# Skip term on ScalarE, state sum and gate on GpSimd, in a two-layer sequence kernel

## The edit

ScalarE writes the skip term into `YX` in the gap (a copy of `XA` with a scale for each partition, one for each half), ahead of its second part of `c_delta`. GpSimd adds all 16 states of a half, state 0 too, and multiplies the half by `ZS`: half 0 after the add of state 23, half 1 after that of state 31. VectorE writes the one-element column after every scan and gates in the last batch alone. Two waits for the adds of GpSimd stand ahead of the reuse of the ring by the scores and their logarithms.

```diff
+        Z_AT = (NS + NS // 2 - 1, NK - 1)
...
                 if has_c1:
+                    part("c_skip", c1)
                     part("c_delta", c1, 1)
...
# GpSimd, add_state
-                if n_ == 0 or on_pe(k, shared):
-                    return
-                pool.wait_ge(sems["clear_done"], raised("clear_done", c, k + 1))
-                if n_ > 1:
-                    pool.wait_ge(sems["y_sum_done"], raised("y_sum_done", c, pool_adds(k, shared) - 1))
-                g.tensor_tensor(out=YX[:, d, :], in0=YX[:, d, :], in1=HS[:, k % N_H, :], op=ALU.add)\
-                    .then_inc(sems["y_sum_done"], 1)
+                if not on_pe(k, shared):
+                    pool.wait_ge(sems["clear_done"], raised("clear_done", c, max(k + 1, LEAD)))
+                    if n_ == 0:
+                        pool.wait_ge(sems["skip_done"], raised("skip_done", c, d + 1))
+                    else:
+                        pool.wait_ge(sems["y_sum_done"], raised("y_sum_done", c, pool_adds(k, shared) - 1))
+                    g.tensor_tensor(out=YX[:, d, :], in0=YX[:, d, :], in1=HS[:, k % N_H, :], op=ALU.add)\
+                        .then_inc(sems["y_sum_done"], 1)
+                for d in range(ND):
+                    if not shared and k == Z_AT[d]:
+                        pool.wait_ge(sems["y_sum_done"], raised("y_sum_done", c, NS * (d + 1)))
+                        g.tensor_tensor(out=YX[:, d, :], in0=YX[:, d, :], in1=ZS[:, d, :], op=ALU.mult)\
+                            .then_inc(sems["yz_done"], 1)
...
# ScalarE
                 elif what == "a_logs":
                     h = c
+                    if h == 0 and b >= 2:
+                        act.wait_ge(sems["y_sum_done"], raised("y_sum_done", b - 2, NK))
...
+                elif what == "c_skip":
+                    act.wait_ge(sems["xa_done"], raised("xa_done", b, ND))
+                    for d in range(ND):
+                        s.activation(YX[:, d, :], XA[:, d, :], ACT.Copy, scale=dsk[:, d:d + 1])\
+                            .then_inc(sems["skip_done"], 1)
...
# VectorE, gate_z
+                if not shared:
+                    return
...
# VectorE, clear
-                d = k // NS
-                if k % NS == 0:
-                    v.scalar_tensor_tensor(out=YX[:, d, :], in0=XA[:, d, :], scalar=dsk[:, d:d + 1],
-                                           in1=HS[:, k % N_H, :], op0=ALU.mult, op1=ALU.add)\
-                        .then_inc(sems["clear_done"], 1)
-                else:
-                    v.memset(clear_of[:, :], 0.0).then_inc(sems["clear_done"], 1)
+                v.memset(clear_of[:, :], 0.0).then_inc(sems["clear_done"], 1)
...
# VectorE, a_score
+                    if u == 0 and b >= 2:
+                        dve.wait_ge(sems["y_sum_done"], raised("y_sum_done", b - 2, NK - N_H // 2))
```

More of the change, by code:

```diff
@@ L213, in build_layer_stack @@
         NK = ND * NS
-        NY = NS - 1
         LEAD, EXTRA = 2, 0
@@ L244, in build_layer_stack @@
             ("bs_ps_done", 1), ("bs3_done", 1), ("bs3T_ps_done", 1), ("bs3T_done", 1),
-            ("spread_done", NK), ("dA_done", NK), ("scan_done", NK), ("clear_done", NK), ("y_sum_done", ND * NY),
+            ("spread_done", NK), ("dA_done", NK), ("scan_done", NK), ("clear_done", NK), ("y_sum_done", NK), ("skip_done", ND),
             ("yz_done", ND), ("oC_ps_done", 2), ("x2_kept", 1), ("yC_done", 1),
@@ L282, in pool_adds @@
         def pool_adds(k, shared):
-            return sum(n % NS != 0 and not on_pe(n, shared) for n in range(max(k, k // NS * NS + 1) + 1))
+            return sum(not on_pe(n, shared) for n in range(k + 1))
         def pe_adds(k):
@@ L965, in gate_z @@
             def gate_z(c, d, shared):
+                if not shared:
+                    return
                 dve.wait_ge(sems["y_sum_done"], raised("y_sum_done", c, pool_adds(NS * d + NS - 1, shared)))
[L968 to L972, removed]
+                dve.wait_ge(pe_sum_done, pe_adds(NS * d + NS - 1))
+                v.tensor_tensor(out=YX[:, d, :], in0=YX[:, d, :], in1=flat(PS[:, 2 * d:2 * d + 2, :]),
+                                op=ALU.add).then_inc(setup_v, 1)
+                dve.wait_ge(setup_v, 10 + d)
                 v.tensor_tensor(out=YX[:, d, :], in0=YX[:, d, :], in1=ZS[:, d, :], op=ALU.mult)\
```

## The program it belongs to

```python
def step(h, inp):
    dt_t, Bs_t, x_t = inp
    h = h * jnp.exp(-A_exp[None] * dt_t[..., None]) + Bs_t[:, None, :]
    return (h, jnp.sum(h, axis=-1) + D * x_t)       # sum over the states, plus the skip term
...
y = ys.transpose(1, 0, 2) * jax.nn.silu(z)          # the gate
return y @ W_out
```

## The kernel as it stood

| what | value |
|---|---|
| time, median of three runs (lowest to highest) | 1729.79 us (1729.65 to 1729.95) |
| the profiled execution, its own time / its span | 1730.11 us / 1728.4 us |
| TensorE (PE) busy | 1289.6 us, 75% |
| VectorE (DVE) busy | 1377.8 us, 80% |
| ScalarE (ACT) busy | 983.7 us, 57% |
| GpSimd (POOL) busy | 723.9 us, 42% |
| scans on VectorE (L986) | 256, 584.1 us, mean 2282 ns |
| adds of states on GpSimd (L566) | 226, 451.4 us, mean 1998 ns |
| mean granted TensorE clock | 0.861 |

### One profiled run, no edit

The page is one execution under the profiler, slowest core; times in us unless marked ns, Lnnn a source line. Parts: engine busy times, 40 slices in busy tenths (PEclk is TensorE's granted clock), DMA queues, the critical chain, the costliest instruction groups (busy, mean ns, idle before and its releaser), DMA issues.

```text
span 1728.4 us, 15988 instructions
## 1 busy us (share of the span) xinstructions
PE 1289.6 (75%) x5036; PEld 672.6 (39%) x5036; DVE 1377.8 (80%) x2474; ACT 983.7 (57%) x1312; POOL 723.9 (42%) x446
## 2 busy tenths in 40 slices
PE   2289578857898878887888788887888787676533
PEld 1234342335224722473236522472246323551133
DVE  2543889997998799888999799879988899429921
ACT  3534756574666657675657566665757564355302
POOL 2001026713672367425661567236643565243311
PEclk9689869986989889996999699988999699876756
DMA  7000000000000100010000100010000000110001
GB/s 203 13 0 1 0 13 1 0 1 28 9 1 1 39 10 25 1 37 12 25 1 1 48 15 11 1 37 12 24 1 25 12 25 1 36 37 13 12 24 37
DMA packets 53334, 34.13 MB, mean 20 GB/s; under 512 B 7145, under 2 KB 50072, under 8 KB 53248
## 3 DMA queue, kind: packets, MB, share of 16 engines
q1 hardware_dynamic: 49152, 25.05, 5.1%
q0 software_dynamic: 4096, 8.05, 1.6%
HBM read 20.32 MB, written 13.11 MB: 19 GB/s over the span
## 4 chain that ended last, share of the span: by engine, by line
PE 31%; issue 28%; DVE 27%; ACT 10%; POOL 2%; DMA 1%; DVEq 0%; SPq 0%; POOLq 0%; ACTq 0%
PE PS L1272 7%; PE PS L1293 6%; DVE bst L896 4%; DVE wide L986 3%; DVE hidden L1052 3%; PE PS L1336 2%; PE PS L1438 2%; DVE wide L1106 2%; PE PS L1508 2%; PE PS L1256 2%; PE PS L1280 2%; PE PS L1302 2%; PE PS L1495 2%; PE PS L1457 1%; DVE mv L902 1%
## 5 line engine op out<-in xcount | busy, mean ns | idle before, releaser
L986 DVE TENSOR_TENSOR_SCAN wide<-wide,PS 128x1024 f32<-128x1024 f32 x256 | 584.1, 2282 | 11.6 <-ACT wide L693 10.7
L566 POOL TENSOR_TENSOR XS<-XS,wide 128x1024 f32<-128x1024 f32 x226 | 451.4, 1998 | 286.4 <-DVE clear_of L1003 281.5
L1272 PE MATMUL PS<-XT,w1b_s 128*128 128x512 f32 x512 | 314.7, 700 | 0.0
L693 ACT ACTIVATE wide<-DT,nega 128x1024 f32<-128x1024 f32 x256 | 290.0, 1139 | 29.6 <-DVE wide L986 27.8
L728 ACT ACTIVATE hidden<-PS,b_s 128x512 f32<-128x512 f32 x256 | 174.6, 683 | 197.0 <-DVE hidden L1052 149.0
L1293 PE MATMUL PS<-hidden,w2b_s 128*128 128x512 f32 x512 | 269.9, 610 | 4.6 <-DVE hidden L1052 4.6
L1052 DVE TENSOR_TENSOR hidden<-hidden,PS 128x512 f32<-128x512 f32 x256 | 168.8, 666 | 45.7 <-PE PS L1280 43.6
L1302 PE MATMUL PS<-bs3T,sel_bs 48*128 48x512 bf16 x512 | 110.1, 433 | 52.5 <-DVE wide L986 41.3
L1293 PEld LDWEIGHTS PS<-hidden,w2b_s 128*128 128x128 f32 x512 | 96.7, 194 | 129.1 <-issue 115.5
L1280 PE MATMUL PS<-g3T,sel_gate 24*128 24x512 bf16 x128 | 51.4, 402 | 94.1 <-DVE hidden L1052 87.1
L598 POOL TENSOR_TENSOR DT<-DT,hidden 128x1024 f32<-128x1024 f32 x16 | 37.5, 2344 | 184.3 <-DVE DT L1191 126.0
(11 more groups left out here) (194 smaller groups left out, 2197.0 us busy)
## 6 DMA issues: line engine op xcount, KB each, us to landing
X<-_attn_hidden_states_dram SPq DMA_DIRECT2D x8, 512.0 KB, 4.1
XD<-slot_x SPq DMA_DIRECT2D x8, 512.0 KB, 5.0
slot_y<-Y SPq DMA_DIRECT2D x8, 512.0 KB, 3.2
out_dram<-Y SPq DMA_DIRECT2D x7, 512.0 KB, 3.5
w1d_s<-in_L_ffn_W_dram SPq DMA_DIRECT2D x1, 2048.0 KB
w2d_s<-in_L_ffn_W_dram SPq DMA_DIRECT2D x8, 256.0 KB
w1b_s<-in_L_ffn_W_dram SPq DMA_DIRECT2D x1, 1024.0 KB
w2b_s<-in_L_ffn_W_dram SPq DMA_DIRECT2D x8, 128.0 KB
```

The lines of the kernel that those rows point to most:

```text
L566: g.tensor_tensor(out=YX[:, d, :], in0=YX[:, d, :], in1=HS[:, k % N_H, :], op=ALU.add)\
L693: s.activation(dA[:, k % N_A, :], DT[:, d, :], ACT.Exp, scale=nega[:, d, n_:n_ + 1])\
L986: v.tensor_tensor_scan(HS[:, k % N_H, :], dA[:, k % N_A, :], flat(PS[:, bank:bank + 2, :]), 0.0, ALU.mult, ALU.add)\
L1272: m.matmul(PS[:, Z0 + j % 2, :], w1b_s[:, e, f * P:(f + 1) * P], XT1[:, h * CH:(h + 1) * CH], start=True, stop=True).then_inc(sems["z_ps_d ...
```

## Expected

The prediction took VectorE to bound the scan stages: 22 us gained in seven stages plus 1 in the last batch, less 7 in the gaps, made 16, cut to 15 for TensorE's low clock: 1715 us, 1707 to 1724 in 8 of 10.

## On the chip

New time over old: 0.9962, so close to no change.

| | before | after |
|---|---|---|
| time, median of eight runs each (lowest to highest) | 1729.87 us (1729.42 to 1735.26) | 1725.55 us (1722.38 to 1726.18) |
| ratio after to before, 95% interval | | 0.9962 (0.9949 to 0.9975) |
| the profiled execution, its own time / its span | 1730.11 / 1728.4 us | 1726.18 / 1724.3 us |
| VectorE busy | 1377.8 us | 1345.0 us |
| GpSimd busy | 723.9 us | 779.7 us |

VectorE lost 32.8 us of work, and the span became 4.1 us shorter. In the changed kernel the scan is L1002, the experts' multiplication L1062, the feed-forward sums of an earlier batch L1027, GpSimd's add L569 and its gate L574, and ScalarE's skip copy L852.

The account below looks back on a forecast made before the run.

Parts of the forecast that it names:

- the gaps: Between scan stages: ScalarE's copies cost 2.1 us, state 0 gives 1.28 back; eight gaps at 0.8 us, 7 us lost.
- VectorE sets the pace of a scan stage: VectorE is busy 90.3 of a stage's 91 us; work leaving it shortens the stage nearly in full, if TensorE keeps up.
- the skip term at state 16: Inside a scan stage, second half: VectorE loses this 1.28 us operation; in the last batch it alone counts, 1 us.
- the gate after state 24: Inside a scan stage, first half: VectorE loses this 1.94 us operation, lengthened by GpSimd adding beside it; seven stages.
- 8 times 1.28: Between stages: state 0's operation leaves VectorE and gives 1.28 us back in each of eight gaps.
- The gate at the end of a stage: Second half's gate, at a stage's end: given no gain, because VectorE waits for TensorE afterwards.
- The skip copies delay the gap by 2.1 us each: Between stages: two 1.04 us ScalarE copies ahead of the absolute value move everything up to the first scan by 2.1 us.
- GpSimd gains two adds and two multiplications of 2.0 us: Inside a scan stage: 8 us more on GpSimd's 64.7 fits in 88 us, ending before TensorE reaches the output projection.
- Less a little where TensorE's clock is low: Where TensorE's clock is low: a small deduction that takes the summed gain from 16 to 15 us.
- The forecast's way to the other side: Scan stages held by TensorE, or GpSimd at 73 of 88 us; only gap cost left, 1737 us; slower given 0.06.

## Looking back

### Why the prediction was wrong

The forecast was 1715 us (1707 to 1724) and the time is 1725.55. The direction was right, and of 15 us forecast 4.3 came. The stretches that VectorE's moved work left became 32 us shorter, and 27 us were given back: 15.6 in the gaps, which the forecast had counted, and 11.4 at the starts of the scan stages, for which it had 1 us. So the gaps took about what was forecast, and the stage starts took the rest. Main cause of the miss: GpSimd begins each scan stage with two adds in a row, and the second holds up VectorE's first pair of sums (1.86 us in place of 0.61), which made the starts of six stages 7.9 us longer. The other 3.5 us lie almost all in one stage in which TensorE stayed longer at its low clock.

- **VectorE sets the pace of a scan stage, and what leaves it there shortens the stage in full.** Right. It was said that the skip term at state 16 and the gate after state 24 would give 22 us in seven stages and 1 in the last. The timelines show 9.5 and 13.1 us, 22.6 together; state 0 gave 9.7 in eight batches, where 8 times 1.28 = 10.2 was expected. With the gate alone moved, scan 24 to 25 lost the same 13.1 us. The gate at the end of a stage was given nothing, and gave nothing: the stretch from the last scan to the next scores is 0.1 us longer than before.
- **The skip copies delay the gap by 2.1 us each.** Right in size: the gaps are 15.6 us longer, 16.8 (8 times 2.1) was said; less the 9.7 us of state 0 that is 5.9, where 7 was forecast (eight times 0.8 is 6.4). It is the sum that agrees: from the last scan of a batch to the next scan 0, single gaps are 0.2 to 3.1 us longer. VectorE's wait for ScalarE's absolute value rose from 61.9 to 80.1 us. With the two copies put ahead of ScalarE's copies of the turned `x1`, where it waits, the kernel took 1708.85 us, 16.7 less than the change, the wait was 65.1 us, and the gaps were 0.5 us longer than before. That loss belongs to the place of the copies, not to the copies: they take 2.17 us in either place.
- **"GpSimd gains two adds and two multiplications of 2.0 us, 8 us on its 64.7; that fits in 88 us."** This step failed. The sum holds (72.2 us measured), but it says nothing of when the work falls. State 0's add has to wait for the clear of state 1, so GpSimd begins each stage with two adds in a row (4.13 us), and the second runs outside the cover of the scan, while VectorE does an operation with both tensors in SBUF. That pair of sums took 1.86 us instead of 0.61, and the stretch from scan 2 to 4 grew by 7.9 us over the batches. The forecast had the hint: it gave the gate's 1.94 us to a GpSimd add beside it, and read that as a saving only. At the end of the same stage, once GpSimd was done, the other half's gate took 1.23 us (timeline of the kernel before):

```profile
523.43 1.23 DVE L973 TENSOR_TENSOR XS<-XS,ZS 128x1024 f32<-128x1024 f32 x1 [0.37 <-POOL XS L566]
```

  With the full add of state 0 taken out of the changed kernel (the state is missing from its sum) the pair took 0.61 us again and the kernel 1719.72 us, 5.8 less; in the kernel with the skip copies earlier the same cut brought 3.5 us. So that this add holds the pair up is shown; its price is 3.5 to 6 us of the 7.9 by the medians, whose intervals overlap, and the rest returned as waits for TensorE and longer gaps. The upper figure also holds batch 0, where TensorE's clock rose earlier without the add.
- **"Less a little where TensorE's clock is low": 1 us.** Too small. In batch 0 alone, scan 4 to 8 is 3.6 us longer. VectorE waited 3.33 us there for TensorE's product with the experts' gate, 1.30 before (timelines, first before, then after):

```profile
256.25 0.69 DVE L1052 TENSOR_TENSOR hidden<-hidden,PS 128x512 f32<-128x512 f32 x1 [1.30 <-PE PS L1280]
```

```profile
258.69 0.69 DVE L1062 TENSOR_TENSOR hidden<-hidden,PS 128x512 f32<-128x512 f32 x1 [3.33 <-PE PS L1292]
```

  The view of busy times has the granted clock from scan 2 on, first before, then after:

```profile
246.70:267.60 20.90, 20.90 (x49) 6.36 (x49) 19.33 (x21) 14.57 (x17) 13.98 (x7) 0.83 0.00 0
```

```profile
247.10:271.60 24.50, 24.50 (x47) 7.06 (x48) 19.52 (x21) 14.59 (x17) 15.97 (x8) 0.66 0.00 0
```

  About the same work (49 and 47 operations) took TensorE 20.9 us at a mean of 0.83 and 24.5 us at 0.66: busy throughout, it stayed at its lower level (1.2 GHz) until about 253 us before and until about 263 us after, and then rose to 2.4. The forecast's way to the other side, TensorE holding the stage, is thus real at the start of this stage. Why the clock rose later here is open. With the sums two steps later, which leaves this stage as it is, the stretch is 3.5 us longer too; with the skip copies earlier it is 1.0 us shorter than before, and with the add of state 0 taken out 0.3 us shorter. With the gate alone moved, the clock rose late in batch 5 instead (3.2 us). So whether the 3.6 us belong to the moved work or to the luck of single executions is not shown.

The Trainium skill, page "SBUF — State Buffer", section "Who interferes with whom", says that a VectorE instruction with two SBUF inputs contends with a GpSimd instruction that reads SBUF, and one with at most one SBUF input, outside the modes that take both ports, does not. The trace agrees: the pair of sums with both tensors in SBUF is held to 1.86 us, while the scan and the experts' multiplication, with one operand in PSUM, stay at 2.28 and 0.66 us beside the same adds.

The repair that seemed nearest, putting the sums two steps later, made the kernel 4.6 us slower than the change (1730.12 us) though the pair took 0.61 us again: the sums had filled the time in which TensorE is slow, and without them VectorE waited up to 3.33 us for it, and in two stages TensorE's clock rose later than in the changed kernel (a mean of 0.65 from scan 2 to 8, against 0.83 and 0.87). With the skip copies earlier as well, where no stage with experts has a mean under 0.82, the later sums cost 1.8 us (1710.68 against 1708.85). That a delay can be seen does not make it worth its length; here part of it covered another wait.

### What to carry to other kernels

When work moves to an idle engine, look at when it falls, not only at whether its sum fits: two operations in a row where there was one can push the second beside an operation of the other engine that it holds up, as the pair of sums here (1.86 us for 0.61). Put moved work where its new engine waits ahead of the chain, not right before the instruction that others wait for; here the place of two copies was worth 16.7 us, four times what the change gained. Before a visible delay is repaired, see what would be waited for without it.

### What the runs showed of the hardware

- ScalarE's copy of 128x1024 with a scale from a column of SBUF took 1137 ns on the mean in the changed kernel, the plain copy of that size 1042 ns; two such copies in a row delayed what follows by 2.07 us.
- GpSimd's multiplication of two 128x1024 f32 tensors takes as long as its add: 1999 and 1996 ns.
- The same program varies by up to 10 us from run to run (the changed kernel without the add of state 0: 1715.45 to 1725.63 us), with a mean granted clock of 0.848 in its two longest executions and 0.853 in the others; the kernel before ran from 1729.34 us at 0.861 to 1738.77 at 0.853. Differences of 3 us in a median are best read with the trace beside them.
